# A gated graph network on one core: the opening laid out anew, with two units ahead of the loop

## The chip, the cores and the metric

One NeuronCore of a Trainium2 chip runs the whole kernel. The metric is the device time of one execution in microseconds. Five engines work side by side and order themselves by semaphores alone: TensorE (PE, its weight loads PEld), VectorE (DVE), ScalarE (ACT), GpSimd (POOL) and SyncE (SP, which issues DMAs). Each engine takes its own instructions strictly in the order in which they were written.

## The reference

`x` is 16 graphs of 512 nodes with 256 features; `adj` is one 512 by 512 matrix, used for both directions. Row by row `x` is normalised (mean, variance, eps 1e-5) and passed through relu: that is the first hidden state `h`. Three steps follow:

```python
a_in = adj @ h;  a_out = adj @ h;  av = concat(a_in, a_out)
z  = sigmoid(av @ w3.T + w3_b + h @ u3.T + u3_b)
r  = sigmoid(av @ w4.T + w4_b + h @ u3.T + u3_b)
hv = tanh(av @ w5.T + w5_b + (r*h) @ u5.T + u5_b)
h  = (1 - z) * h + z * hv
```

The result is `x + h`.

## The kernel before

Since both halves of `av` are the same, POOL adds the two halves of w4, w3 and w5 once (`sum_halves`, L326). The 16 graphs go as eight pairs (`p`), two sets (`s`) to a pair. A *unit* `j` (0 to 5) is one step of one set: set `j % 2`, step `j // 2`. All engines have a function `slot(p, j, ...)` that writes out their part of a unit; `pairs` strings them together, partly in a hardware loop over `p`. Unit (0, 0), with the argument `first`, carries the rest of the set-up in its slots.

Every matmul is done in three passes with operands split in a high and a low float32r part (`products`, L346: high by high, high by low, low by high). Who makes the parts: ScalarE copies the high part (`copy`, L494, or `relu`, L497), VectorE subtracts it for the low part (`low`, L602, or `relu_low`, L606).

A unit on TensorE is 84 matmuls of 128x512: `candidate_end` of the unit before (u5, 12), `aggregate` (adjacency, 24: two feature halves `c` by four contraction parts `m` by three passes), `hidden_part` (u3, 12), then w4 (12, onto u3 for the gate r), w3 (12) and w5 (12). PSUM has eight banks: 0, 1 `turned`, 2, 3 `agg_z`, 4, 5 `u_r`, 6, 7 `cand_ps`.

On VectorE a unit is, in this order: new state of the unit before and its block transposes (`new_h`, `turn_blocks`), low parts of the hidden state, a_lo, in some units normalisation, block transposes (`turn_first`) and statistics for the next pair, rh, rh_lo, the sum for z, the low part of the next state by nodes, keep. The hidden state goes from feature rows to node rows through DRAM (`hop`), the first state of a set the other way (`hop_to_features`, DMAs f_bounce and f_feats); the first set of the first pair alone is turned by TensorE (`turn_first`, L359).

The opening, up to unit (0, 0):

- SP issues the loads of x (set 0), adj, u3, w4, x (set 1), w3, w5, u5, then two copies x_in to x_out (`keep_x`). ScalarE's queue issues the five bias loads, each as two rows of 128, into `bias_rows`.
- VectorE takes statistics (L611, L616), POOL adds eps (L320) and raises to the power −1/2 (L322), VectorE normalises (L623); ScalarE and VectorE split both halves of the state (hn_hi, hn_lo); only then do they split the four adjacency banks.
- TensorE waits for adj, turns it (`prepare`, L380: four transposes to a bank, banks 2 to 5), turns the first state, and aggregates half by half: `c` outside, `m` inside. Behind `c` = 0 it turns u3 and w4, behind `c` = 1 w3 and w5 (L392) and, with one more transpose (L452), the bias rows into columns.
- After normalisation POOL sums w4 and w3, then takes set 1's deviation, then sums w5.

`prepare(i)` on TensorE turns item `i` of `PREP` into bank `PREP_BANK[i]`; the function of the same name on ScalarE and VectorE splits it. The semaphores `prep_turned`, `prep_hi` and `prep_lo` count these three steps.

Of the kernel before, what the change touches and what calls it, by code (L numbers as in the profile page):

```python
# [11 lines left out]
P = 128  # L12
# [8 lines left out]
def gated_graph_network(nc, x, adj, w3_w, w3_b, u3_w, u3_b, w4_w, w4_b, w5_w, w5_b, u5_w, u5_b, out):  # L21
# [6 lines left out]
    with ctx:  # L28
# [36 lines left out]
        bias_rows = sb("bias_rows", [5 * C, P])  # L65
# [22 lines left out]
        half_ready, rows_summed, bias_turned = sem("half_ready"), sem("rows_summed"), sem("bias_turned")  # L88
        bias_copied, bias_ready = sem("bias_copied"), sem("bias_ready")
# [35 lines left out]
        PREP_BANK = [2, 3, 4, 5, 6, 7, 6, 7, 6]  # L125
        EARLY = M + 2
# [84 lines left out]
        def _(sp):  # L211
# [56 lines left out]
            def slot(p, j, first, last):  # L268
# [12 lines left out]
                if j == UNITS - 1 and not last:  # L281
                    store_and_refill(p, 0)
# [8 lines left out]
            load_weight("u5", u5_w)  # L291
            for s in range(SETS):
                keep_x(0, s)
# [47 lines left out]
        def _(pe):  # L341
# [29 lines left out]
            def prepare(i):  # L371
# [9 lines left out]
                else:  # L381
# [4 lines left out]
                    if i >= EARLY:  # L386

                        pe.wait_ge(prep_hi, i - 1)
                        pe.wait_ge(prep_lo, i - 1)
# [12 lines left out]
            def aggregate(p, j, first):  # L402
                s = j % SETS
                if j < SETS:
                    pe.wait_ge(first_hi, graph(p, s))
                    pe.wait_ge(first_lo, graph(p, s))
                else:
                    pe.wait_ge(hn_hi_ready, later(p, j))
                    pe.wait_ge(hn_lo_ready, later(p, j))
                if not first:  # L410
                    pe.wait_ge(z_summed, unit(*before(p, j)))
                for c in range(C):
                    cols = slice(c * P, (c + 1) * P)
                    for m in range(M):
                        if first:

                            pe.wait_ge(prep_hi, max(m, c) + 1)
                            pe.wait_ge(prep_lo, max(m, c) + 1)
                        done = products(agg_z[c], [(hn_hi[s][:, m, cols], hn_lo[s][:, m, cols],
                                                    adjT_hi[:, m, :], adjT_lo[:, m, :])],  # L420
                                        start=m == 0, stop=m == M - 1)
                    done.then_inc(agg_done, 1)
                    if first and c == 0:
                        for i in range(M, EARLY):
                            prepare(i)
# [17 lines left out]
            def slot(p, j, first, last):  # L443
# [10 lines left out]
                hidden_part(p, j, first)  # L454
                pe.wait_ge(a_hi_ready, unit(p, j))
                pe.wait_ge(a_lo_ready, unit(p, j))
                if first:
                    pe.wait_ge(prep_hi, EARLY)
                    pe.wait_ge(prep_lo, EARLY)
# [3 lines left out]
                if first:  # L463
                    prepare(len(PREP) - 1)
                    pe.wait_ge(prep_hi, EARLY + 1)
                    pe.wait_ge(prep_lo, EARLY + 1)
# [10 lines left out]
            pe.wait_ge(ident_ready, 1)  # L477
            for m in range(M):
# [8 lines left out]
        def _(act):  # L487
            act.wait_ge(half_ready, 1)
            act.activation(warm[:, :], minus_half[:, 0:1], ACT.Sigmoid)
            for i, b in enumerate(BIASES):  # L490
                act.dma_start(bias_rows[C * i:C * (i + 1), :], b.rearrange("(c p) -> c p", p=P)).then_inc(bias_loaded, 16)

# [5 lines left out]

            def split_first(p, s):
                for t in range(2):  # L500
                    b = parts_of_bank(t)
                    act.wait_ge(normed, graph(p, s, t))
                    relu(hn_hi[s][:, b, :], h_first[s][:, b, :]).then_inc(first_hi, 1)
# [25 lines left out]
            def slot(p, j, first, last):  # L529
# [11 lines left out]
                if first:  # L541
                    for i in range(EARLY, EARLY + 2):
                        prepare(i)
                    act.wait_ge(bias_turned, 1)
                    copy(bias_cols[:, :, :],
                         turned[0][:, 0:5 * C].rearrange("p (b c) -> p b c", c=C)).then_inc(bias_copied, 1)
# [3 lines left out]
                if first:  # L550
                    act.wait_ge(bias_ready, 3)
# [4 lines left out]
                if first:  # L556
                    prepare(len(PREP) - 1)
# [7 lines left out]
                if j == 0:  # L565
# [20 lines left out]
            for i in range(M, EARLY):  # L586
                prepare(i)
# [8 lines left out]
        def _(dve):  # L596
# [11 lines left out]
            def statistics(p, s):  # L608
# [8 lines left out]
                last.then_inc(stats_ready, 1)  # L617

# [7 lines left out]

            def split_first(p, s):
                for t in range(2):
                    b = parts_of_bank(t)
                    dve.wait_ge(first_hi, graph(p, s, t))  # L630
                    relu_low(hn_lo[s][:, b, :], h_first[s][:, b, :], hn_hi[s][:, b, :]).then_inc(first_lo, 1)
# [71 lines left out]
            def slot(p, j, first, last):  # L703
                s = j % SETS
                if not first:
                    q = before(p, j)
                    for c in range(C):
                        new_h(*q, c)
                        turn_blocks(*q, c)
                    if q[1] < UNITS - SETS:  # L710
# [6 lines left out]
                if first:  # L717
                    for i in range(EARLY, EARLY + 2):
                        prepare(i)
                    dve.wait_ge(bias_copied, 1)  # L720
                    for g, (b0, b1) in enumerate(((1, 0), (2, 0), (3, 4))):
                        dve.tensor_tensor(gate_bias[:, g, :], bias_cols[:, b0, :], bias_cols[:, b1, :],
                                          ALU.add).then_inc(bias_ready, 1)
                    normalise(0, 1)
# [6 lines left out]
                if first:  # L731
                    prepare(len(PREP) - 1)
# [13 lines left out]
                if j == 0:  # L746
                    take_first(p, 1)
                    if not first:
                        add_x(p - 1, 1)
# [13 lines left out]
            split_first(0, 0)  # L763
            for m in range(M):
                prepare(m)
            take_first_turned()
            statistics(0, 1)
            for i in range(M, EARLY):
                prepare(i)
# [30 lines left out]
```

## Time and profile before

| | |
|---|---|
| median of 3 runs | 937.93 us (937.83 to 937.98) |
| the profiled execution's own time | 938.42 us |
| its span, first to last instruction | 936.6 us |
| PE busy | 923.3 us, 99% of the span |
| DVE busy | 703.5 us, 75% |
| ACT busy | 492.6 us, 53% |
| POOL busy | 29.5 us, 3% |
| mean DMA rate | 100 GB/s, 93.53 MB |

Busy shares are taken over the span. TensorE's matmuls are pipelined, so their durations overlap: a matmul of 128x512 is listed with 0.39 us, while the next starts sooner. The profiled execution is 0.49 us longer than the median of the timed runs; the 1.8 us between its own time and its span lie outside the first and last instruction.

### The profile page before, as it was taken

The numbers are of one execution on the slowest core, as the hardware profiler recorded it, in microseconds if no ns is written. First come the engines' busy times: TensorE is split into PE (matmuls) and PEld (weight loads), VectorE is DVE, ScalarE is ACT, GpSimd is POOL, SyncE is SP. The second block draws the span as 40 slices with busy tenths as digits, with TensorE's granted clock in tenths as the row PEclk, the third lists the DMA queues.
The fourth block names the chain that finished last, engine by engine and source line by source line (L and its number), as shares of the span: only waits on it lengthen the run. The fifth ranks groups of instructions, "written<-read, shape, count | busy, mean of one in ns | idle before, by whom it ended". The sixth has DMA issues, their size and how long they took to land.

```text
span 936.6 us, 11934 instructions
## 1 busy us (share of the span) xinstructions
PE 923.3 (99%) x4085; PEld 764.5 (82%) x4085; DVE 703.5 (75%) x1227; ACT 492.6 (53%) x813; POOL 29.5 (3%) x42
## 2 busy tenths in 40 slices
PE   6999999999999999999999999999999999999997
PEld 5888888888888888888888888888888888888886
DVE  6777877688776787777877778776887579876765
ACT  4654455554555456545555456545554455555543
POOL 3000000000000000000000010000000000000000
PEclk9999999999999999999999999999999999999999
DMA  6221342213422133222332322323233222331112
GB/s 224 91 91 45 110 152 99 90 45 121 147 90 90 67 130 116 90 103 76 112 112 89 119 83 96 128 90 112 89 112 122 79 91 90 128 123 64 46 45 90
DMA packets 54162, 93.53 MB, mean 100 GB/s; under 512 B 5882, under 2 KB 39172, under 8 KB 54020
## 3 DMA queue, kind: packets, MB, share of 16 engines
q1 hardware_dynamic: 54128, 93.35, 27.7%
q8 instruction: 8, 0.13, 0.1%
q14 instruction: 6, 0.05, 0.0%
q10 hardware_dynamic: 20, 0.01, 0.0%
HBM read 44.05 MB, written 40.89 MB: 91 GB/s over the span
## 4 chain that ended last, share of the span: by engine, by line
PE 97%; DVE 1%; issue 1%; POOL 0%; ACT 0%; DMA 0%; POOLq 0%; DVEq 0%
PE bank L346 97%; DVE adjT_lo L602 0%; DVE hn_lo L606 0%; DVE h_last L678 0%; DVE cand L676 0%; DVE stats L611 0%; POOL w_rows L326 0%; DVE hf_lo L606 0%; POOL rstd L322 0%; PE bank L392 0%; DVE x_out L684 0%; DVE h_first L623 0%; DMA x_in<-in_x 0%; ACT cand L591 0%; ACT hn_hi L497 0%
## 5 line engine op out<-in xcount | busy, mean ns | idle before, releaser
L735 DVE TENSOR_TENSOR rh<-r_buf,hf 128x512 f32<-128x512 f32 x96 | 65.7, 689 | 135.0 <-ACT r_buf L554 135.0
L346 PE MATMUL bank<-adjT_hi,hn_hi 128*128 128x512 f32 x384 | 149.5, 389 | 0.8 <-DVE adjT_lo L602 0.8
L346 PE MATMUL bank<-adjT_hi,hn_lo 128*128 128x512 f32 x384 | 149.4, 389 | 0.0
L346 PE MATMUL bank<-adjT_lo,hn_hi 128*128 128x512 f32 x384 | 149.4, 389 | 0.0
L579 ACT ACTIVATE cand<-bank,gate_bias 128x512 f32<-128x512 f32 x94 | 64.8, 690 | 100.6 <-PE bank L346 100.6
L494 ACT ACTIVATE a_hi<-bank 128x512 fp32r<-128x512 f32 x96 | 56.9, 593 | 109.3 <-PE bank L346 109.2
L554 ACT ACTIVATE r_buf<-bank,gate_bias 128x512 f32<-128x512 f32 x96 | 66.2, 690 | 68.8 <-PE bank L346 68.8
L602 DVE TENSOR_TENSOR a_lo<-bank,a_hi 128x512 fp32r<-128x512 f32 x96 | 65.4, 682 | 43.6 <-ACT a_hi L494 43.6
L494 ACT ACTIVATE u_kept<-bank 128x512 f32<-128x512 f32 x96 | 57.5, 599 | 73.4 <-PE bank L346 73.4
L346 PEld LDWEIGHTS bank<-adjT_hi,hn_hi 128*128 128x128 f32 x384 | 72.1, 188 | 15.9 <-issue 1.0
L346 PEld LDWEIGHTS bank<-adjT_hi,hn_lo 128*128 128x128 f32 x384 | 72.1, 188 | 15.0
L346 PEld LDWEIGHTS bank<-adjT_lo,hn_hi 128*128 128x128 f32 x384 | 72.1, 188 | 14.9
L691 DVE TENSOR_TENSOR cand<-z_buf,cand 128x512 f32<-128x512 f32 x94 | 62.8, 669 | 27.9 <-ACT cand L579 27.9
L346 PE MATMUL bank<-hf_hi,u3T_hi 128*128 128x512 f32 x192 | 74.8, 390 | 0.0
L346 PE MATMUL bank<-a_hi,w3T_hi 128*128 128x512 f32 x192 | 74.8, 389 | 0.0
L346 PE MATMUL bank<-a_hi,w3T_lo 128*128 128x512 f32 x192 | 74.7, 389 | 0.0
L346 PE MATMUL bank<-hf_hi,u3T_lo 128*128 128x512 f32 x192 | 74.7, 389 | 0.0
L346 PE MATMUL bank<-a_lo,w3T_hi 128*128 128x512 f32 x192 | 74.7, 389 | 0.0
L346 PE MATMUL bank<-a_hi,w4T_lo 128*128 128x512 f32 x192 | 74.7, 389 | 0.0
L346 PE MATMUL bank<-hf_lo,u3T_hi 128*128 128x512 f32 x192 | 74.7, 389 | 0.0
L346 PE MATMUL bank<-a_hi,w4T_hi 128*128 128x512 f32 x192 | 74.7, 389 | 0.0
L346 PE MATMUL bank<-a_lo,w4T_hi 128*128 128x512 f32 x192 | 74.7, 389 | 0.0
(88 smaller groups left out, 1847.4 us busy)
## 6 DMA issues: line engine op xcount, KB each, us to landing
h_bounce<-h_blocks SPq DMA_DIRECT2D x47, 512.0 KB, 2.6
h_nodes<-h_bounce SPq DMA_DIRECT2D x188, 128.0 KB, 2.8
x_in<-in_x SPq DMA_DIRECT2D x16, 512.0 KB, 4.6
x_out<-x_in SPq DMA_DIRECT2D x16, 512.0 KB, 2.9
f_bounce<-f_blocks SPq DMA_DIRECT2D x15, 512.0 KB, 2.6
f_feats<-f_bounce SPq DMA_DIRECT2D x60, 128.0 KB, 2.8
out<-x_out SPq DMA_DIRECT2D x14, 512.0 KB, 2.7
w_rows<-in_L_gnn_w_w SPq DMA_DIRECT2D x3, 512.0 KB, 8.3
```

Source lines behind the costliest of these rows:

```text
L346: last = pe.matmul(dst[:, :], w, m, start=start and i == 0, stop=stop and i == len(passes) - 1, skip_group_check=onto)
L494: return act.activation(dst, src, ACT.Copy)
L554: act.activation(r_buf[:, c, :], u_r[c][:, :], ACT.Sigmoid, bias=gate_bias[:, 0, c:c + 1]).then_inc(r_ready, 1)
L579: act.activation(cand[:, c, :], cand_ps[c][:, :], ACT.Tanh, bias=gate_bias[:, 2, c:c + 1]).then_inc(cand_ready, 1)
L602: return dve.tensor_tensor(dst, src, f32(hi), ALU.subtract)
L691: dve.tensor_tensor(cand[:, c, :], z_buf[:, c, :], cand[:, c, :], ALU.mult).then_inc(zc_ready, 1)
L735: dve.tensor_tensor(rh[:, c, :], r_buf[:, c, :], hf[s][:, c, :], ALU.mult).then_inc(rh_ready, 1)
```

## The change

The loop's edges move: units (0, 0) and (0, 1) stand ahead of the loop, which then runs from unit 2 of a pair to unit 1 of the next, and the last four units stand behind it. Before, one unit stood ahead and five behind.

TensorE begins with 28 transposes of the identity into bank 0, which nothing reads. The adjacency goes to banks 4 to 7, and each weight's `prepare` waits for the item that used its bank (`BANK_FREE`). The first aggregation runs with the contraction part `m` outside and the feature half `c` inside; u3 is turned between parts 1 and 2, w4 behind the aggregation, w3 and w5 behind the hidden part, u5 behind w4's matmuls.

ScalarE and VectorE split half 0 of the first state, adjacency 0 and 1, half 1, adjacency 2 and 3. The eps is added by VectorE, in `statistics`, in every pair. POOL starts the weight sums when both first_lo halves are done, and does all three before set 1's deviation. VectorE's statistics of set 1 move from ahead of the first unit to behind a_lo in it. `take_first(0, 1)` moves from unit (0, 0) to (0, 1) on ScalarE and VectorE. The bias columns are loaded directly as columns, by SP.

```diff
-        PREP_BANK = [2, 3, 4, 5, 6, 7, 6, 7, 6]
-        EARLY = M + 2
+        PREP_BANK = [4, 5, 6, 7, 4, 6, 7, 6, 7]
+        BANK_FREE = {M: 1, M + 1: 3, M + 2: 4, M + 3: M + 2, M + 4: M + 3}
+        WARMING = 28
...
-            slot(0, 0, True, False)
+            for j in range(SETS):
+                slot(0, j, True, False)
             with eng.Fori(0, PAIRS - 1) as p:
-                for j in range(1, UNITS):
+                for j in range(SETS, UNITS):
                     slot(p, j, False, False)
-                slot(p + 1, 0, False, False)
-            for j in range(1, UNITS):
+                for j in range(SETS):
+                    slot(p + 1, j, False, False)
+            for j in range(SETS, UNITS):
                 slot(PAIRS - 1, j, False, True)
...
             load_weight("u5", u5_w)
+            for i, b in enumerate(BIASES):
+                sp.dma_start(bias_cols[:, i, :], b.rearrange("(c p) -> p c", p=P),
+                             allow_slow_non_contiguous=True).then_inc(bias_loaded, 16)
...
             def inverse_deviation(p, s):
-                pool.wait_ge(stats_ready, once(p, s))
-                pool.sem_inc(pool_passed, 1)
-                pool.tensor_scalar(var_eps[:, :], mean_var[s][:, :, 1], EPS, None, ALU.add).then_inc(eps_added, 1)
                 pool.wait_ge(eps_added, once(p, s))
...
             inverse_deviation(0, 0)
-            pool.wait_ge(normed, 2)
+            pool.wait_ge(first_lo, 2)
             sum_halves("w4")
             sum_halves("w3")
+            sum_halves("w5")
             inverse_deviation(0, 1)
-            sum_halves("w5")
...
+                def block(c, m):
                     cols = slice(c * P, (c + 1) * P)
+                    return products(agg_z[c], [(hn_hi[s][:, m, cols], hn_lo[s][:, m, cols],
+                                                adjT_hi[:, m, :], adjT_lo[:, m, :])],
+                                    start=m == 0, stop=m == M - 1)
+
+                if first:
                     for m in range(M):
+                        if m == M // 2:
+                            prepare(M)
+                            pe.wait_ge(first_hi, graph(0, 0))
+                            pe.wait_ge(first_lo, graph(0, 0))
+                        pe.wait_ge(prep_hi, m + 1)
+                        pe.wait_ge(prep_lo, m + 1)
+                        for c in range(C):
+                            done = block(c, m)
+                            if m == M - 1:
+                                done.then_inc(agg_done, 1)
+                    return
...
                 aggregate(p, j, first)
                 if first:
-                    for i in range(EARLY, EARLY + 2):
-                        prepare(i)
-                    pe.wait_ge(bias_loaded, 16 * len(BIASES))
-                    pe.wait_ge(hf0_lo_ready, graph(0, 0))
-                    pe.transpose(turned[0][:, 0:5 * C], bias_rows[:, :],
-                                 ident[0:5 * C, 0:5 * C]).then_inc(bias_turned, 1)
+                    prepare(M + 1)
                 hidden_part(p, j, first)
+                if first:
+                    prepare(M + 2)
+                    prepare(M + 3)
...
             pe.wait_ge(ident_ready, 1)
+            for _ in range(WARMING):
+                pe.transpose(turned[0][:, 0:P], ident[:, :], ident[:, :])
...
-            split_first(0, 0)
-            for m in range(M):
-                prepare(m)
+            split_half(0, 0, 0)
+            prepare(0)
+            prepare(1)
+            split_half(0, 0, 1)
+            prepare(2)
+            prepare(3)
             take_first_turned()
-            for i in range(M, EARLY):
-                prepare(i)
+            prepare(M)
+            prepare(M + 1)
...
                     last = dve.bn_aggr(mean_var[s][:, m, :], stats[:, m, :])
                 last.then_inc(stats_ready, 1)
+                dve.wait_ge(stats_ready, once(p, s))
+                dve.tensor_scalar(var_eps[:, :], mean_var[s][:, :, 1], EPS, None, ALU.add).then_inc(eps_added, 1)
...
                         new_h(*q, c)
                         turn_blocks(*q, c)
+                    if opening:
+                        take_first(0, 1)
...
                 if first:
-                    for i in range(EARLY, EARLY + 2):
-                        prepare(i)
-                    dve.wait_ge(bias_copied, 1)
+                    statistics(0, 1)
+                    dve.wait_ge(bias_loaded, 16 * len(BIASES))
                     for g, (b0, b1) in enumerate(((1, 0), (2, 0), (3, 4))):
                         dve.tensor_tensor(gate_bias[:, g, :], bias_cols[:, b0, :], bias_cols[:, b1, :],
                                           ALU.add).then_inc(bias_ready, 1)
+                    prepare(M + 2)
+                    prepare(M + 3)
                     normalise(0, 1)
                     turn_first(0, 1, fresh=True)
```

The order `split_half`, `prepare` of ScalarE stands on VectorE in the same way, where `statistics(0, 1)` is taken out of it. In unit (0, 0) ScalarE has `prepare(M + 2)` and `prepare(M + 3)` behind the two u_kept copies, and `prepare(M + 4)` behind the two r gates; TensorE has `prepare(M + 4)` between w4 and w3.

## Rows read from the trace of the kernel before

**Rows 1.** TensorE's waits, whole run: us in total, times, longest.

```profile
PE bank L380 <- DMA adj_rows<-in_adj: 7.1, 1, 7.1
...
PE bank L346 <- DVE adjT_lo L602: 0.8, 1, 0.8
PE bank L392 <- POOL w_rows L326: 0.5, 1, 0.5
```

**Rows 2.** The chain of waits: start us, us, what.

```profile
27.19 901.72 PE bank L346 x3978
```

**Rows 3.** Timeline, TensorE: start, us, what, count, idle time before and its releaser.

```profile
7.13 3.66 PE L380 MATMUL bank<-ident,adj_rows 128*128 128x128 f32 x16 [7.13 <-DMA adj_rows<-in_adj]
10.59 1.32 PE L359 MATMUL bank<-ident,h_first 128*128 128x128 f32 x8
12.73 0.47 PE L346 MATMUL bank<-adjT_hi,hn_hi 128*128 128x512 f32 x1 [0.82 <-DVE adjT_lo L602]
...
15.54 0.60 PE L392 MATMUL bank<-ident,u_rows 128*128 128x128 f32 x4
...
16.33 0.48 PE L346 MATMUL bank<-adjT_hi,hn_hi 128*128 128x512 f32 x1
...
35.22 0.39 PE L346 MATMUL bank<-adjT_hi,hn_hi 128*128 128x512 f32 x1
```

**Rows 4.** Timeline, POOL, 6.5 to 12 us.

```profile
6.79 0.23 POOL L320 TENSOR_SCALAR var_eps<-mean_var 128x4 f32<-128x4 f32 x1 [5.32 <-issue]
7.10 1.04 POOL L322 TENSOR_TENSOR rstd<-var_eps,minus_half 128x4 f32<-128x4 f32 x1
9.64 1.79 POOL L326 TENSOR_TENSOR w_rows<-w_rows 128x512 f32<-128x512 f32 x1 [1.50 <-DVE h_first L623]
```

**Rows 5.** Timeline, VectorE, 9.5 to 14.5 us.

```profile
9.61 0.69 DVE L606 SCALAR_TENSOR_TENSOR hn_lo<-h_first,hn_hi 128x512 fp32r<-128x512 f32 x1
10.26 1.72 DVE L606 SCALAR_TENSOR_TENSOR hn_lo<-h_first,hn_hi 128x512 fp32r<-128x512 f32 x1
11.91 2.47 DVE L602 TENSOR_TENSOR adjT_lo<-bank,adjT_hi 128x512 fp32r<-128x512 f32 x4
```

**Rows 6.** Timeline, VectorE, 15.5 to 41.5 us.

```profile
15.50 1.39 DVE L611 BATCH_NORM_STATS2 stats<-x_in 128x6 f32<-128x256 f32 x4
17.03 0.38 DVE L616 BATCH_NORM_AGGREGATE mean_var<-stats 128x2 f32<-128x6 f32 x4
...
22.19 0.29 DVE L722 TENSOR_TENSOR gate_bias<-bias_cols 128x2 f32<-128x2 f32 x3
22.40 1.38 DVE L623 TENSOR_SCALAR h_first<-x_in,mean_var,rstd 128x256 f32<-128x256 f32 x4
23.70 1.30 DVE L639 STREAM_TRANSPOSE f_blocks<-h_first 128x512 f32<-128x512 f32 x2
28.00 0.69 DVE L602 TENSOR_TENSOR u5T_lo<-bank,u5T_hi 128x512 fp32r<-128x512 f32 x1 [3.01 <-ACT u5T_hi L494]
...
33.60 1.43 DVE L602 TENSOR_TENSOR hf_lo<-hf,hf_hi 128x512 fp32r<-128x512 f32 x2
...
36.17 0.69 DVE L691 TENSOR_TENSOR cand<-z_buf,cand 128x512 f32<-128x512 f32 x1
...
40.30 1.25 DVE L602 TENSOR_TENSOR hf_lo<-hf,hf_hi 128x512 fp32r<-128x512 f32 x2
```

**Rows 7.** Timeline, ScalarE, 8.9 to 12.2 us.

```profile
8.95 1.28 ACT L497 ACTIVATE hn_hi<-h_first 128x512 fp32r<-128x512 f32 x2 [6.72 <-DVE h_first L623]
10.13 2.04 ACT L494 ACTIVATE adjT_hi<-bank 128x512 fp32r<-128x512 f32 x4
```

**Rows 8.** One half-microsecond window: busy per engine, PEclk, DMA share, GB/s.

```profile
16.00:16.50 0.50, 0.50 (x7) 0.50 (x6) 0.50 (x3) 0.32 (x1) 0.00 (x0) 1.00 0.19 74
```

**Rows 9.** Timeline, SP's queue and ScalarE, around the first feature hop.

```profile
27.87 1.76 SPq L265 DMA_DIRECT2D f_feats<-f_bounce  x4
...
32.10 0.63 ACT L497 ACTIVATE hf<-f_feats 128x512 f32<-128x512 f32 x1 [0.51 <-DMA f_feats<-f_bounce]
```

More of the change, by code:

```diff
@@ L266, in hop_to_features, with slot @@
                                  rows[f]).then_inc(feats_landed, 16)
-            def slot(p, j, first, last):
+            def slot(p, j, opening, last):
+                first = opening and j == 0
                 if first:
@@ L385, in prepare @@
                         pe.wait_ge(w_loaded[name], 16)
-                    if i >= EARLY:
-                        pe.wait_ge(prep_hi, i - 1)
-                        pe.wait_ge(prep_lo, i - 1)
+                    done_with = BANK_FREE[i]
+                    pe.wait_ge(prep_hi, done_with)
+                    pe.wait_ge(prep_lo, done_with)
                     for i_c in range(C):
@@ L403, in aggregate @@
                 s = j % SETS
-                if j < SETS:
+                if first:
+                    pe.wait_ge(first_hi, graph(0, 0, 0))
+                    pe.wait_ge(first_lo, graph(0, 0, 0))
+                elif j < SETS:
                     pe.wait_ge(first_hi, graph(p, s))
@@ L411, in aggregate @@
                     pe.wait_ge(z_summed, unit(*before(p, j)))
+                def block(c, m):
+                    cols = slice(c * P, (c + 1) * P)
+                    return products(agg_z[c], [(hn_hi[s][:, m, cols], hn_lo[s][:, m, cols],
+                                                adjT_hi[:, m, :], adjT_lo[:, m, :])],
+                                    start=m == 0, stop=m == M - 1)
+                if first:
+                    for m in range(M):
+                        if m == M // 2:
[9 more added lines that the diff above has]
+                    return
                 for c in range(C):
-                    cols = slice(c * P, (c + 1) * P)
                     for m in range(M):
[L415 to L421, printed above, removed]
+                        done = block(c, m)
                     done.then_inc(agg_done, 1)
-                    if first and c == 0:
-                        for i in range(M, EARLY):
-                            prepare(i)
             def hidden_part(p, j, first):
@@ L441, in hidden_part, with slot @@
                     linear("u3", u_r[c], c, hf_hi[s], hf_lo[s]).then_inc(u_done, 1)
-            def slot(p, j, first, last):
+            def slot(p, j, opening, last):
+                first = opening and j == 0
                 if not first:
@@ L447, in slot @@
                 if first:
[L448 to L453 removed]
+                    prepare(M + 1)
                 hidden_part(p, j, first)
+                if first:
+                    prepare(M + 2)
+                    prepare(M + 3)
                 pe.wait_ge(a_hi_ready, unit(p, j))
                 pe.wait_ge(a_lo_ready, unit(p, j))
[L457 to L459 removed]
                 for c in range(C):
@@ L497, in relu, with split_half @@
                 return act.activation(dst, src, ACT.Relu)
+            def split_half(p, s, t):
+                b = parts_of_bank(t)
+                act.wait_ge(normed, graph(p, s, t))
+                relu(hn_hi[s][:, b, :], h_first[s][:, b, :]).then_inc(first_hi, 1)
             def split_first(p, s):
                 for t in range(2):
-                    b = parts_of_bank(t)
-                    act.wait_ge(normed, graph(p, s, t))
-                    relu(hn_hi[s][:, b, :], h_first[s][:, b, :]).then_inc(first_hi, 1)
+                    split_half(p, s, t)
             def take_first_turned():
@@ L527, in prepare, with slot @@
                 copy(prep_parts(i)[0], bank[PREP_BANK[i]][:, :]).then_inc(prep_hi, 1)
-            def slot(p, j, first, last):
+            def slot(p, j, opening, last):
+                first = opening and j == 0
                 s = j % SETS
@@ L540, in slot @@
                     copy(a_hi[:, c, :], agg_z[c][:, :]).then_inc(a_hi_ready, 1)
-                if first:
-                    for i in range(EARLY, EARLY + 2):
-                        prepare(i)
-                    act.wait_ge(bias_turned, 1)
-                    copy(bias_cols[:, :, :],
-                         turned[0][:, 0:5 * C].rearrange("p (b c) -> p b c", c=C)).then_inc(bias_copied, 1)
                 for c in range(C):
@@ L556, in slot @@
                 if first:
-                    prepare(len(PREP) - 1)
+                    prepare(M + 4)
                 for c in range(C):
@@ L564, in slot @@
                     split_first(0, 1)
-                if j == 0:
+                if j == 0 and not first:
                     take_first(p, 1)
@@ L625, in normalise, with split_half @@
                     last.then_inc(normed, 1)
+            def split_half(p, s, t):
+                b = parts_of_bank(t)
+                dve.wait_ge(first_hi, graph(p, s, t))
+                relu_low(hn_lo[s][:, b, :], h_first[s][:, b, :], hn_hi[s][:, b, :]).then_inc(first_lo, 1)
             def split_first(p, s):
                 for t in range(2):
-                    b = parts_of_bank(t)
-                    dve.wait_ge(first_hi, graph(p, s, t))
-                    relu_low(hn_lo[s][:, b, :], h_first[s][:, b, :], hn_hi[s][:, b, :]).then_inc(first_lo, 1)
+                    split_half(p, s, t)
             def turn_first(p, s, fresh=False):
@@ L701, in turn_blocks, with slot @@
                               src[:, c, :].rearrange("p (m q i) -> p m q i", m=M, i=32)).then_inc(blocks_turned, 1)
-            def slot(p, j, first, last):
+            def slot(p, j, opening, last):
+                first = opening and j == 0
                 s = j % SETS
@@ L709, in slot @@
                         turn_blocks(*q, c)
+                    if opening:
+                        take_first(0, 1)
                     if q[1] < UNITS - SETS:
@@ L723, in slot @@
                                           ALU.add).then_inc(bias_ready, 1)
+                    prepare(M + 2)
+                    prepare(M + 3)
                     normalise(0, 1)
@@ L731, in slot @@
                 if first:
-                    prepare(len(PREP) - 1)
+                    prepare(M + 4)
                 for c in range(C):
@@ L745, in slot @@
                     split_first(0, 1)
-                if j == 0:
+                if j == 0 and not first:
                     take_first(p, 1)
-                    if not first:
-                        add_x(p - 1, 1)
+                    add_x(p - 1, 1)
                 if j == UNITS - 1:
@@ L762, in _ @@
             normalise(0, 0)
-            split_first(0, 0)
-            for m in range(M):
-                prepare(m)
+            split_half(0, 0, 0)
+            prepare(0)
+            prepare(1)
+            split_half(0, 0, 1)
+            prepare(2)
+            prepare(3)
             take_first_turned()
-            statistics(0, 1)
-            for i in range(M, EARLY):
-                prepare(i)
+            prepare(M)
+            prepare(M + 1)
             pairs(dve, slot)
```

15 lines of the change are left out of this document (3 added, 12 removed).

## The prediction, made before the change was run

> **What bounds the kernel now.** I read the profile page first (engine shares), then the waits of TensorE over the whole run, then the chain of waits, and then the timeline of each engine over the first 41 us. In the list of TensorE's waits the reader is to see that only the opening is in it: 7.1 us for the adjacency, 0.8 us for the first low part of it, 0.5 us for POOL's weight sum (besides 1.9 us in the tail, which is not touched) [rows 1]. From 27.19 us the chain is one unbroken piece of TensorE, 901.72 us for 3978 matmuls, 0.2267 us each [rows 2]. So the loop and everything in it runs at TensorE's pace. What the change does to the time is how much earlier (or later) that unbroken stream stands, and nothing else: I follow TensorE to the first matmul of the second unit's "hidden part" (u3 of set 1), where in the kernel before the stream is closed already. The second unit's aggregation starts at 35.22 [rows 3] and is 24 matmuls, 5.44 us, so that point is 40.66 us before. I look for it after.
>
> **Why the first aggregation waits until 12.73.** Its first matmul was released by VectorE's first adjT_lo [rows 3], and VectorE came late to that because of hn_lo: the first took 0.69 us, the second 1.72 us, beside POOL's sum of w4 from 9.64 to 11.43 [rows 4, 5]. The Trainium skill (SBUF — State Buffer, Who interferes with whom) says that a VectorE instruction with two SBUF inputs and a GpSimd instruction that reads SBUF exclude each other for a whole instruction; the trace agrees (1.72 against 0.69 us), and the rule bears on rival 1 too.
>
> **The change part by part.**
>
> *Variance plus eps on VectorE.* POOL's var_eps and its hand-over cost 0.31 us (6.79 to 7.10) [rows 4]. In its place VectorE waits for its own bn_aggr, 0.14 us as between bn_stats and bn_aggr (16.89 to 17.03), and does a tiny operation, 0.10 us as gate_bias, 0.29 for three [rows 6]. Gain 0.07; I take 0.1 (0 to 0.3). Normalisation, the first hn_hi among it, moves from 8.95 to 8.85 [rows 7].
>
> *Halves in a new order, POOL behind first_lo.* ScalarE: hn_hi 8.85 to 9.49; the next instruction starts 0.59 behind (8.95, 10.13 for two) and adjT_hi takes 0.60 [rows 7]: ready at 10.04. VectorE: hn_lo 9.51 to 10.18, its next instruction 0.60 behind the start (four adjT_lo in 2.47) [rows 5], so adjT_lo 0 from 10.11 to 10.78. TensorE followed by 0.15 us before (11.91 + 0.67 to 12.73), so it starts at 10.93 instead of 12.73: 1.8 us (1.4 to 2.1). The later blocks don't bind: hn_lo 1 and adjT_lo 2, 3 end before 13.3, and TensorE wants them from 14.1 on, since contraction part 0 now serves both feature halves.
>
> *Warming.* 28 transposes from about 1.5 us. The sixteen adjacency transposes run 7.13 to 10.59, 0.216 us each; the u3 and w4 transposes, eight, run 15.54 to 16.33, 0.10 each [rows 3]: the 1.2 and the 2.4 GHz level (the granted-clock column reads 1.00 in a row such as [rows 8], so the pace has to tell). 28 by 0.216 is at most 6.05 us, done by 7.6. I price it at nothing: even at the slow pace bank k of the adjacency is turned by 8.3, 9.2, 10.0, 10.9, and ScalarE takes them at 9.4, 9.9, 11.0, 11.5. It secures the pace of the first matmuls, no more. The Trainium skill (TensorE: Matmul & The Clock Gate, Part 4: PE-mode transpose) says that transpose-mode work does not engage the faster clock. The trace disagrees: from 7.13 to 11.91 the engine ran transposes alone, and the next twelve matmuls, 12.73 to 15.54, took 2.81 us, full pace [rows 3].
>
> *TensorE's list in the first unit.* Twelve matmuls behind a switch take 2.81 (12.73 to 15.54), twelve without 2.72; four weight transposes 0.40 (eight in 0.79) [rows 3]. So: 10.93; two adjacency parts to 13.74; u3 turned 14.14; two parts 16.95; w4 turned 17.35; u3 20.16; w3 and w5 turned 20.95; w4 23.76; u5 turned 24.16; w3 26.97; w5 29.69; u5 32.41; aggregation of unit 1 37.85. The POOL sums of w4, w3, w5 now run from 12.0 to at most 17.4 (three by 1.79) and are wanted at 16.95 and 20.16, so the 0.5 us wait of [rows 1] is gone, and the bias transposes with it. If nothing else bound, the gain would be 40.66 − 37.85 = 2.8 us.
>
> *What is late next: VectorE's queue.* It stands idle from about 15.6 until w4 is turned (16.95 + 0.64, and 0.60 for ScalarE's copy): w4T_lo starts at 18.2. From there VectorE has no gap: w4T_lo and two a_lo, 3 by 0.60, to 20.02; the statistics of set 1, put in here now, 1.91 (15.50 to 17.41), then 0.14 and var_eps 0.10, to 22.17; three gate_bias 0.21 (22.19 to 22.40), to 22.38; w3T_lo and w5T_lo 1.20, to 23.58; normalisation and block transposes 2.52 (22.40 to 25.00, overlapping 0.08), to 26.10 [rows 6]. Then u5T_lo, and from it to the first cand the same instructions as before without two hf_lo: 36.17 − 28.00 − (1.43 − 0.08) = 6.82, to 32.92; both new states with their block transposes 4.13 (36.17 to 40.30), to 37.05; two hf_lo 1.25, to 38.30 [rows 6]. Plus 0.15, TensorE may start set 1's hidden part at 38.45: it wants it at 37.85 and waits 0.6 us. On the way u5T_lo (26.79 + 0.15) and the second rh_lo (estimated 3.3 us behind u5T_lo's start, five instructions 0.60 apart and one wait: 29.4 + 0.15) reach TensorE just in time for 26.97 and 29.69, so those margins of 0.03 and 0.15 are no cover: what VectorE loses, TensorE loses. Take_first moved out of ScalarE's unit 0 needs the feature hop, which landed 7.1 us after the block transposes (25.00 to 32.10) [rows 6, 9], now 33.2, and its four copies are done by 35.5, ahead of VectorE's turn at 37.0.
>
> *Bias columns.* Five DMAs of single elements, moved from ScalarE's queue to SP's behind all weights and ahead of the x copies. Wanted at 22.17. No row shows single elements. Lower bound: nothing (hidden). Upper: begun only when loads and copies are done (DMA share falls to 0.19 at 16.0 to 16.5 [rows 8]), and one after the other, each as long as one of the four f_feats: 27.87 to 32.10 less three issues of 0.44 is 2.9, five are 14.5, to 30.9 [rows 9]: 8.7 us late. Four of one queue did land 4.2 us after the first's issue; five at that take 4.7, to 21. I take 0, by that row. The x copies behind them are wanted a hundred microseconds later.
>
> *Loop and other edges.* Two units ahead of the loop, the same number of units in all: nothing, since TensorE showed no wait at any loop edge [rows 2]. In the loop VectorE gets 0.24 us more at two units of six, under a stream that never waited for it; bounds 0 to 3.4 us (seven passes, twice 0.24) were it all to show, taken 0 by [rows 2].
>
> **Sum.** 40.66 − 38.45 = 2.2 us. The profiled execution takes 938.42 (span 936.6 and 1.8 around), so 936.2; the median of the runs is 0.49 lower, 937.93, so 935.7. Own range of this case: −0.6 us if VectorE makes up the wait, ±0.3 for the first matmul, +0.5 for small hand-overs on VectorE: 935.0 to 936.3.
>
> **Rivals.**
> 1. *VectorE's queue gives most of it back.* gate_bias reads two SBUF inputs and meets POOL's power of 1.04 us [rows 4] (22.3 to 23.3); held for its whole length VectorE slips 1.0, and so does the stream: 936.7. For it: hn_lo was held just so [rows 5]. Against: by the sum gate_bias is through as the power begins. Biases that land by 24 do the same (22.17 to 24: 1.8, 937.5).
> 2. *The bias columns land very late.* They stand in front of w3T_lo, w5T_lo, the normalisation and u5T_lo in VectorE's queue, so TensorE stops at w3 or w5. From a landing at 24.4 the gain is gone, from 26.3 on the kernel is slower than before by over 0.2%; at the upper bound 935.7 + 8.7 = 944.4. Against it: the four f_feats overlapped [rows 9].
> 3. *Transposes don't warm.* The first matmuls at half pace for as long as the slow stretch of before at most, 7.13 to about 11 [rows 3]: 3.9 us at half, 1.95 lost: 937.6. Only the Trainium skill's sentence above speaks for it.
> 4. *The gain isn't there:* adjT_lo or first_lo waits as before, TensorE starts near 12.5: VectorE's later chain shifts with it, 937.3.
>
> **How the numbers follow.** Forecast 0.62; rival 1 0.20, of which a sixth still ends below 936.05; rival 2 0.08; rival 3 0.04; rival 4 0.06. 0.2% is 1.88 us, about what a measurement of this kernel can tell from no change: faster means under 936.05, slower over 939.8. The forecast's own range crosses 936.05 at its upper end (a tenth of it). Faster 0.56 + 0.03 + some of a better case, 0.61; slower from rival 2, 0.07; within, 0.32. Range 934.8 to 937.2: the gain of 2.8 us and 0.3 at the lower end, rival 1 and half of 3 and 4 at the upper.
>
> **What would show it.** First aggregation matmul near 10.9 released by adjT_lo; second hn_lo at 0.7 us; no wait for w_rows; gate_bias near 22.2 without a wait for a DMA; set 1's hidden part near 38.4, released by hf_lo, the only wait of TensorE between the two. Wrong if gate_bias waits on the bias columns, if the first matmuls stand 0.4 us apart, or if TensorE waits again in the loop.

## The result and the profile after

The changed kernel takes 935.5 us (median of 11 runs, 935.42 to 935.86) against 937.93 us before: ratio 0.9975, 95% interval 0.9965 to 0.9984, 2.43 us less. The forecast was 935.7.

| | before | after |
|---|---|---|
| the profiled execution's own time | 938.42 us | 935.58 us |
| its span | 936.6 us | 933.8 us |
| PE busy | 923.3 us (99%) | 927.2 us (99%) |
| DVE busy | 703.5 us (75%) | 704.6 us (75%) |
| ACT busy | 492.6 us (53%) | 492.1 us (53%) |
| POOL busy | 29.5 us (3%) | 23.3 us (2%) |
| mean DMA rate | 100 GB/s, 93.53 MB | 100 GB/s, 93.55 MB |

TensorE's waits over the whole run, changed kernel (us in total, times, longest; it answers to [rows 1]):

```profile
PE bank L370 <- DVE h_last L695: 1.9, 2, 1.0
PE bank L487 <- POOL ident L319: 1.5, 1, 1.5
PE bank L349 <- issue: 0.2, 1, 0.2
```

The waits for the adjacency, for adjT_lo and for POOL's weight sum are gone from the list. What is left in the opening is the identity, and 0.2 us that the list puts down to no releaser. The chain of waits shows the unbroken stream, which stood at 27.19 in [rows 2], begin anew at set 1's hidden part:

```profile
37.55 0.17 issue
37.72 888.37 PE bank L349 x3918
```

The timeline of TensorE in the opening (answers to [rows 3]):

```profile
1.54 5.96 PE L487 MATMUL bank<-ident 128*128 128x128 f32 x28 [1.54 <-POOL ident L319]
7.34 2.09 PE L383 MATMUL bank<-ident,adj_rows 128*128 128x128 f32 x16
9.26 1.04 PE L362 MATMUL bank<-ident,h_first 128*128 128x128 f32 x8
10.39 0.47 PE L349 MATMUL bank<-adjT_hi,hn_hi 128*128 128x512 f32 x1
...
37.16 0.39 PE L349 MATMUL bank<-adjT_hi,hn_lo 128*128 128x512 f32 x1
37.72 0.47 PE L349 MATMUL bank<-hf_hi,u3T_hi 128*128 128x512 f32 x1 [0.17 <-issue]
```

The adjacency's sixteen transposes now take 2.09 us instead of 3.66, and the first aggregation matmul starts at 10.39. The last matmul of the second aggregation starts at 37.16, so the next was due at 37.39; it came at 37.72, 0.33 us late. VectorE's timeline shows why the first is early and the second late (answers to [rows 5] and [rows 6]):

```profile
4.17 1.41 DVE L623 BATCH_NORM_STATS2 stats<-x_in 128x6 f32<-128x256 f32 x4 [4.17 <-DMA x_in<-in_x]
...
8.95 0.69 DVE L618 SCALAR_TENSOR_TENSOR hn_lo<-h_first,hn_hi 128x512 fp32r<-128x512 f32 x1
9.56 1.28 DVE L614 TENSOR_TENSOR adjT_lo<-bank,adjT_hi 128x512 fp32r<-128x512 f32 x2
10.76 0.68 DVE L618 SCALAR_TENSOR_TENSOR hn_lo<-h_first,hn_hi 128x512 fp32r<-128x512 f32 x1
...
17.72 0.69 DVE L614 TENSOR_TENSOR w4T_lo<-bank,w4T_hi 128x512 fp32r<-128x512 f32 x1 [2.52 <-ACT w4T_hi L501]
...
21.55 0.29 DVE L741 TENSOR_TENSOR gate_bias<-bias_cols 128x2 f32<-128x2 f32 x3
...
32.24 0.68 DVE L708 TENSOR_TENSOR cand<-z_buf,cand 128x512 f32<-128x512 f32 x1
...
36.37 2.45 DVE L614 TENSOR_TENSOR hf_lo<-hf,hf_hi 128x512 fp32r<-128x512 f32 x4
```

The second hn_lo takes 0.68 us (1.72 before). The first adjT_lo ends near 10.24 (9.56 and 0.68), and TensorE follows by 0.15 as it did before. Its own transposes end only just ahead of that, so the list of waits names no wait there. gate_bias has no idle time in front of it, so the bias columns were there. From w4T_lo at 17.72 VectorE has no gap above 0.1 us until hf_lo. Of the four hf_lo, the first two are set 1's; at 0.60 us apart the second ends near 37.6, and TensorE goes on at 37.72.

### The profile page after: what moved, and what is told of

It reads as the page before. It is cut to its first block, busy times and chain, and to the rows that moved or that the text cites. A ratio compares the mean times of both kernels' runs of the same rounds, so it can differ in the third digit from the quotient of the medians.

```text
span 933.8 us, 11967 instructions
## 1 busy us (share of the span) xinstructions
PE 927.2 (99%) x4112; PEld 768.0 (82%) x4112; DVE 704.6 (75%) x1243; ACT 492.1 (53%) x812; POOL 23.3 (2%) x26
## 2 busy tenths in 40 slices
DMA packets 55503, 93.55 MB, mean 100 GB/s; under 512 B 7232, under 2 KB 40512, under 8 KB 55360
## 4 chain that ended last, share of the span: by engine, by line
PE 99%; DVE 0%; issue 0%; ACT 0%; POOL 0%; POOLq 0%; DVEq 0%
PE bank L349 98%; PE bank L487 1%; PE bank L394 0%; PE bank L383 0%; DVE h_last L695 0%; DVE cand L693 0%; DVE x_out L701 0%; PE bank L362 0%; ACT cand L603 0%; PE bank L370 0%; POOL ident L319 0%; POOL ident L316 0%; POOLq L319 0%; POOL minus_half L317 0%; DVEq L692 0%
```

## The experiments

Times are medians of runs timed beside the kernel before on the same chip (937.89 to 938.01 us in the three groups, which ran on three chips). The 95% interval of a ratio to the kernel before is 0.09 to 0.12% to either side, about 0.9 to 1.1 us. A smaller difference rests on the traces, and on whether the ranges of the runs overlap.

**1. Without the warming.**

```diff
-        WARMING = 28
+        WARMING = 0
```

> The changed kernel without its 28 warming transposes. Theory on record (the adjacency banks are turned in time even at the slow pace, so the warming is worth nothing by itself): within 0.2 us of the changed kernel, 935.5. Rival (the first state's eight transposes stand behind the adjacency on TensorE, and the prediction left them out of that step): adjacency 7.1 to 10.6 at 0.216 us each, first state to 11.5 or 12.3, first aggregation matmul near 11.6 to 12.3 instead of 10.39, loss 1.2 to 1.9 us, 936.7 to 937.4.

Measured: 937.07 us (936.0 to 937.55), 1.57 above the changed kernel. TensorE's timeline:

```profile
7.01 3.66 PE L383 MATMUL bank<-ident,adj_rows 128*128 128x128 f32 x16 [7.01 <-DMA adj_rows<-in_adj]
10.47 1.34 PE L362 MATMUL bank<-ident,h_first 128*128 128x128 f32 x8
11.56 0.48 PE L349 MATMUL bank<-adjT_hi,hn_hi 128*128 128x512 f32 x1
```

The rival was right and the price on record wrong. Nothing released the first matmul at 11.56; it stood behind TensorE's own twenty-four transposes, most of them at the slow pace. In this profile that is 1.17 us later than in the changed kernel; the runs spread over 1.5 us, where the changed kernel's spread over 0.4.

**2. The kernel before, POOL behind first_lo.**

```diff
-            pool.wait_ge(normed, 2)
+            pool.wait_ge(first_lo, 2)
```

> The kernel before with one edit: POOL starts the weight sums when both first_lo halves are done. Theory (the second hn_lo of before was held by POOL's sum): second hn_lo 0.7 instead of 1.72 us, first aggregation matmul near 11.6 instead of 12.73, and TensorE still waits some 0.5 us for the sum of w5: gain 1.1 us, 936.8. Rival (the hold-up is something else in the opening, or what is won is lost again in the wait for w5, which grows): 937.4 to 937.9.

Measured: 937.21 us (937.11 to 937.33), a gain of 0.80, between the two times expected; the runs don't overlap with those of the kernel before (937.87 to 938.28). The second hn_lo is no longer held (1.34 us for both). But the way to the gain is not the one expected. TensorE's first matmul stands behind its own transposes (no releaser) and begins slowly:

```profile
10.38 1.92 PE L359 MATMUL bank<-ident,h_first 128*128 128x128 f32 x8
11.95 0.74 PE L346 MATMUL bank<-adjT_hi,hn_hi 128*128 128x512 f32 x1
```

What went is the wait for w5's sum: of the opening, the list of TensorE's waits now names the adjacency alone (6.9 us). In the kernel before, the chain of waits over the first 40 us runs not through the first aggregation at all, but from the held hn_lo through adjT_lo into these pieces:

```profile
14.38 1.20 DVE hf_lo L606 x2
15.57 1.33 DVE stats L611 x4
...
17.92 0.09 POOL rstd L322
...
18.94 1.28 POOL w_rows L326
...
20.26 0.66 PE bank L392 x4
```

Each of these waited for the one before, so the hold-up of hn_lo came through to w5's sum, and TensorE waited there. The 0.8 us in front of the first aggregation were partly slack, since TensorE waited 0.5 us again at w5.

**3. The kernel before, warming alone.**

```diff
             pe.wait_ge(ident_ready, 1)
+            for _ in range(28):
+                pe.transpose(turned[0][:, 0:P], ident[:, :], ident[:, :])
```

> The kernel before with the 28 warming transposes alone. Theory (its first aggregation waits for VectorE's held second hn_lo, not for TensorE's pace): no change within 0.3 us, 937.9. Rival (the warming carries most of the gain, since the changed kernel without it lost 1.6 of 2.4 us): 936.4.

Measured: 938.89 us (937.83 to 939.75): in the median about 1 us slower than before, in none of the ways expected. The runs scatter, and some are as fast as the kernel before (interval of the ratio 0.9998 to 1.0016), so the loss is not there in every run. The profiled one took the median time. TensorE's timeline, and windows over it (width, busy of PE, PEld, DVE, ACT, POOL, then the granted clock, DMA share, GB/s):

```profile
12.04 0.47 PE L346 MATMUL bank<-adjT_hi,hn_hi 128*128 128x512 f32 x1 [2.01 <-DVE adjT_lo L604]
...
14.12 0.63 PE L346 MATMUL bank<-adjT_lo,hn_hi 128*128 128x512 f32 x1
14.55 0.63 PE L346 MATMUL bank<-adjT_hi,hn_lo 128*128 128x512 f32 x1
```
```profile
10.04:12.04 2.00, 0.00 (x0) 0.03 (x1) 2.00 (x3) 2.00 (x5) 1.20 (x2) 1.00 1.07 311
12.04:13.00 0.96, 0.95 (x4) 0.83 (x5) 0.96 (x2) 0.96 (x3) 0.80 (x1) 1.00 0.87 222
...
14.00:15.00 1.00, 1.00 (x4) 0.71 (x4) 1.00 (x3) 0.00 (x0) 0.00 (x0) 0.50 1.04 426
```

TensorE was through with its transposes early and stood 2.01 us until adjT_lo. Some 1.3 us after it resumed, the granted clock fell to 0.50 (1.2 GHz), and matmuls stood 0.43 us apart until 16.26. The first twelve took 4.22 us instead of 2.81 [rows 3]; of these 1.4 us about 0.5 came back, since the wait for w5's sum is gone from the list. So in this execution the warming is paid back with interest, because TensorE must pause behind it.

**4. The kernel before, warming and POOL behind first_lo.** The edits of 2 and 3 together.

> The kernel before with both: warming transposes, and POOL behind first_lo. POOL's wait alone brought 0.8 us and left TensorE's first aggregation matmul at 11.95, behind its own slow transposes, when VectorE's adjT_lo was done at 11.14. Theory (the two limits stand one behind the other, so each edit pays only with the other): first matmul near 11.3, gain over before 1.1 to 1.5 us, 936.5 to 936.9. Rival (they only add): 0.8 plus what warming alone brings, 937.2.

Measured: 937.25 us (937.09 to 938.13), a gain of 0.68, not to be told from that of POOL's wait alone. The first matmul did move to 11.18, at full pace, but the list of waits shows where it went:

```profile
PE bank L346 <- ACT adjT_hi L496: 1.0, 1, 1.0
PE bank L392 <- POOL w_rows L326: 0.8, 1, 0.8
```

The first of these two waits is really one for VectorE. The first matmul asks only for the first adjT_hi, done near 10.2, and for the first adjT_lo, which ends near 11.03; TensorE follows by 0.15. The list names the third adjT_hi, which happens to end at that moment. My theory (each pays only with the other) falls; the wait for w5's sum takes all that TensorE won in front.

**5. The kernel before, both and the sum of w5 first.** The edits of 4, and:

```diff
             sum_halves("w3")
-            inverse_deviation(0, 1)
             sum_halves("w5")
+            inverse_deviation(0, 1)
```

> The kernel before with three edits: warming, POOL behind first_lo, and the sum of w5 ahead of set 1's deviation. With the first two, TensorE still waited 0.8 us for the sum of w5 (18.2 to 19.0), which stands behind VectorE's statistics and POOL's power. Theory (three limits in series: the held hn_lo, TensorE's slow transposes, the sum of w5): that wait goes too, gain over before 1.4 to 1.6 us, 936.4. Rival (another wait takes its place, VectorE's w5T_lo or a_lo): 937.1.

Measured: 936.34 us (936.01 to 936.47), a gain of 1.55, as expected. In the opening only the identity and the wait that the list puts down to adjT_hi are left (again the first adjT_lo: 10.27 and 0.68, and 0.15):

```profile
PE bank L346 <- ACT adjT_hi L496: 1.0, 1, 1.0
```

The step from 0.68 to 1.55 is the order of w5's sum alone. Three limits stood in series in the kernel before, and the one that ended last took what the others gave. How much of it needs the warming is not shown, as the order of w5's sum was not run without it.

**6. The changed kernel, halves ahead of the adjacency.** ScalarE and VectorE:

```diff
-            split_half(0, 0, 0)
-            prepare(0)
-            prepare(1)
-            split_half(0, 0, 1)
-            prepare(2)
-            prepare(3)
+            split_first(0, 0)
+            for m in range(M):
+                prepare(m)
```

> The changed kernel with both halves of the first state split ahead of the adjacency again, on ScalarE and VectorE. Theory (the second hn_hi and hn_lo stand ahead of the first adjacency block again, 0.6 us each, partly side by side): first aggregation matmul 0.5 to 0.6 us later, 10.9, and all behind it: 936.0. Rival (TensorE is itself busy until 10.1, so most of it is hidden): 935.6.

Measured: 936.27 us (936.09 to 936.5), 0.77 slower than the changed kernel; the first matmul at 11.01:

```profile
11.01 0.47 PE L349 MATMUL bank<-adjT_hi,hn_hi 128*128 128x512 f32 x1 [0.99 <-ACT adjT_hi L501]
```
```profile
10.18 2.48 DVE L611 TENSOR_TENSOR adjT_lo<-bank,adjT_hi 128x512 fp32r<-128x512 f32 x4
```

Here too the first adjT_lo is what TensorE waited for (10.18 and 0.68, and 0.15). It starts at 10.18 instead of 9.56, behind both hn_lo. The theory holds, a little above its size (0.62 us on the first matmul).

**7. The changed kernel, feature half outside.** The first aggregation with `for c` around `for m`, and `prepare(M)` behind `c` = 0.

> The changed kernel with the first aggregation half by half again (feature half outside, contraction part inside, u3 turned between the halves). Theory (adjT_lo 2 ends at 12.04, and the first half now wants it at 11.8): TensorE waits 0.4 us once, everything behind is 0.4 later, 935.9. Rival (the order carries more, as two adjacency blocks are wanted in 0.7 us instead of 1.4): 936.5.

Measured: 936.02 us (935.88 to 936.3), 0.52 slower. TensorE waits twice for an adjT_lo:

```profile
10.22 0.47 PE L349 MATMUL bank<-adjT_hi,hn_hi 128*128 128x512 f32 x1 [0.34 <-DVE adjT_lo L614]
...
12.01 0.47 PE L349 MATMUL bank<-adjT_hi,hn_hi 128*128 128x512 f32 x1 [0.16 <-DVE adjT_lo L614]
```

The first wait is not the work of the edit: TensorE was through with its transposes a little earlier in this profile, and experiments 8 and 12, with the order of the change, have it too (0.20 and 0.34). The second is: the third adjacency block was due at 11.69 and came at 12.01. As expected, the order by contraction part gives VectorE time for that block.

**8. The changed kernel, POOL started at normed.**

```diff
-            pool.wait_ge(first_lo, 2)
+            pool.wait_ge(normed, 2)
```

> The changed kernel with POOL's weight sums started at the second normed half again, not behind first_lo. Theory (since two adjacency blocks, which read one operand from PSUM, now stand between the two hn_lo, POOL's first sum runs beside them and is over when the second hn_lo comes): within 0.15 us, 935.5, that is the wait is worth nothing in the new order. Rival (the sum holds one of the two hn_lo for up to a microsecond as before): 936.0 to 936.5.

Measured: 935.48 us (935.39 to 935.62): no difference. POOL's first sum, which w4's landing let go at 9.19, ran beside the two adjT_lo, and the second hn_lo, starting as the sum ended, was not held:

```profile
9.19 1.42 POOL L329 TENSOR_TENSOR w_rows<-w_rows 128x512 f32<-128x512 f32 x1 [1.88 <-DMA w_rows<-in_L_gnn_w_w]
```
```profile
9.39 1.28 DVE L614 TENSOR_TENSOR adjT_lo<-bank,adjT_hi 128x512 fp32r<-128x512 f32 x2
10.58 0.68 DVE L618 SCALAR_TENSOR_TENSOR hn_lo<-h_first,hn_hi 128x512 fp32r<-128x512 f32 x1
```

Worth 0.8 us in the old order, nothing in the new one. Where a sum and the second hn_lo met, VectorE stood (1.72 us [rows 5]); beside the two adjT_lo, which have one operand in PSUM, it didn't (1.28 us for both, as in the changed kernel).

**9. The changed kernel, eps added on POOL.** `inverse_deviation` and `statistics` as in the kernel before.

> The changed kernel with the addition of eps back on POOL. Theory (the prediction's term of 0.1; from bn_aggr's end to the power it was 0.51 us before and is 0.35 now): 0.1 to 0.2 us slower, 935.65. Rival (hidden by TensorE, or by VectorE's shorter queue): 935.4 to 935.5.

Measured: 935.87 us (935.63 to 936.0), 0.37 slower, more than either time expected; the ranges of the two kernels overlap. From the landing of x to normalisation it took 3.52 us (4.17 to 7.69) against 3.35 in the changed kernel; these 0.17 are the term. A second place shows it again: VectorE stands in front of set 1's normalisation until POOL's power is done.

```profile
23.16 1.38 DVE L638 TENSOR_SCALAR h_first<-x_in,mean_var,rstd 128x256 f32<-128x256 f32 x4 [0.20 <-POOL rstd L328]
```

Set 1's hidden part starts at 37.92 instead of 37.72, so the trace accounts for 0.20 of the 0.37; the rest stays open. (In this profile the warming also ended later, and the adjacency's transposes started at 7.55 instead of 7.34.)

**10. The kernel before, loop edges alone.** `pairs` as in the change, with `first` for unit (0, 0) only; take_first stays in unit 0.

> The kernel before with the loop's edges moved only: two units ahead of the loop, the loop from unit 2 to unit 1 of the next pair, four units behind; take_first stays in unit 0. Theory (TensorE waits at no loop edge): no change within 0.2 us, 937.9. Rival (the edge itself costs or saves time): 0.5 us or more either way.

Measured: 937.92 us (937.71 to 938.09), no change. The edges themselves cost and save nothing.

**11. The changed kernel, take_first(0, 1) back in unit 0.** Two units still stand ahead of the loop; on ScalarE and VectorE:

```diff
-                    if opening:
-                        take_first(0, 1)
...
-                if j == 0 and not first:
+                if j == 0:
                     take_first(p, 1)
```

> The changed kernel with take_first(0, 1) back in unit (0, 0), ahead of z and keep on ScalarE and VectorE; the two units ahead of the loop stay. Theory (VectorE's queue is full from w4T_lo on, and the features land near 32.7): VectorE stands until 33.9, a_lo of unit (0, 1) ends near 43.3 instead of 40.0, TensorE waits some 3 us ahead of w4: 938.4, the whole gain lost. Rival (the wait is hidden as it was before, since only what TensorE needs next counts): 935.2 to 935.5.

Measured: 940.57 us (940.04 to 941.56), 5.1 slower than the changed kernel, 2.6 slower than before. The wait has the expected place and length, and the loss is larger than it. TensorE's list of waits, its timeline and the windows behind it:

```profile
PE bank L349 <- DVE a_lo L612: 3.3, 1, 3.3
```
```profile
43.56 0.47 PE L349 MATMUL bank<-a_hi,w4T_hi 128*128 128x512 f32 x1 [3.35 <-DVE a_lo L612]
```
```profile
43.50:44.50 1.00, 0.94 (x4) 0.84 (x5) 0.00 (x0) 0.00 (x0) 0.00 (x0) 1.00 0.00 0
44.50:47.50 3.00, 3.00 (x8) 2.32 (x8) 0.69 (x1) 0.69 (x1) 0.00 (x0) 0.50 0.54 152
```

Behind a pause of 3.35 us the granted clock fell to 0.50 again, and eight matmuls took 0.2 us more each, 1.6 us together. Moving take_first is the part of "two units ahead of the loop" that counts: VectorE's queue was full, and in its old place take_first held it for a DMA.

**12. The changed kernel, statistics earlier.** VectorE alone:

```diff
                 if first:
-                    statistics(0, 1)
                     dve.wait_ge(bias_loaded, 16 * len(BIASES))
...
             prepare(M)
+            statistics(0, 1)
             prepare(M + 1)
             pairs(dve, slot)
```

> The changed kernel with the statistics of set 1 moved on VectorE from behind a_lo to between u3T_lo and w4T_lo, where VectorE stands idle for 2.5 us. Theory (in the changed kernel VectorE's queue from w4T_lo to hf_lo is what TensorE waits for at set 1's hidden part): that wait goes, the hidden part follows the aggregation without a pause, gain 0.3 to 0.4 us, 935.1. Rival (the pause of 0.33 us is TensorE's own switch and not a wait): no change, 935.5.

Measured: 935.14 us (935.1 to 935.19), 0.36 faster than the changed kernel, without overlap of the runs, and 0.9969 (0.9957 to 0.9981) of the kernel before. The 0.2 us of `issue` at the hidden part are no longer in the list of waits; it has the tail, the identity and this:

```profile
PE bank L349 <- DVE adjT_lo L614: 0.3, 1, 0.3
```

In the chain of waits the unbroken stream now begins ahead of the hidden part:

```profile
23.87 901.75 PE bank L349 x3978
```

So the last wait of the opening was VectorE's queue, and this version beats both kernels.

## Why the prediction was right, and where it was not

*The sum.* It put set 1's hidden part at 38.45 and the gain at 2.2 us; the trace shows 37.72, and the median 2.43. The difference in position is mostly a late x: in the profiled execution of before x landed at 4.66, in the others here between 3.98 and 4.26. That 0.49 (4.66 to 4.17) fits what that execution was longer than the median, which the sum had taken off the time but not off the positions. With it off, the steps read: first aggregation 10.44 forecast, 10.39 measured; w4T_lo 17.71 and 17.72; second unit's hidden part due 37.36 and 37.39, started 37.96 and 37.72.

*VectorE's queue as the next limit* is shown by the trace and by experiment 12. Its wait was 0.33 instead of 0.6 us: from w4T_lo to the second set's hf_lo VectorE needed 19.9 us (17.72 to 37.62), the sum had 20.1, and TensorE followed by 0.1 instead of 0.15.

*The warming, priced at nothing, is the step that failed.* It asked only whether each adjacency bank is turned in time for ScalarE, and left out the first state's eight transposes, which stand behind the sixteen on the same engine, ahead of the first aggregation. The price is 1.57 us (experiment 1), since the first matmul then stands at 11.56. The total didn't suffer because the warming was in the kernel, and the sum started from VectorE. That was luck in part: the first matmul could keep VectorE's time only at TensorE's fast pace, and the step had held that nothing hung on the pace. With it, the transposes were through by 10.30, just in time. That adjT_lo set the start, as forecast, is shown by experiment 12: there TensorE waits 0.34 us for it and starts at the same 10.39. Rival 3, that transposes don't warm, fell: the adjacency's transposes after the warming ran in 2.09 instead of 3.66 us. The rule cited there of the Trainium skill (TensorE: Matmul & The Clock Gate, Part 4: PE-mode transpose), that transpose-mode work does not engage the faster clock, is contradicted by these rows too.

*POOL behind first_lo.* That POOL's sum held the second hn_lo was right, and experiment 2 gives the edit 0.8 us in the kernel before. That it binds through the first aggregation is not what the chain of the kernel before shows: there it came through w5's sum (experiments 2 and 4). And in the new order this edit is worth nothing (experiment 8); what pays there is the interleaving (0.77) and the order by contraction part (0.52).

*Eps on VectorE*, 0.1 in the sum, is 0.17 at normalisation, 0.20 at set 1's hidden part and 0.37 in the time. *Loop edges*, nothing, right (experiment 10). VectorE's 0.24 us more in the loop, bounded by 3.4 us, cost nothing either: from 37.72 on the changed kernel's stream is unbroken. *Take_first* was counted as harmless in its new place, which held; that its old place would have cost 5.1 us was not in the sum.

*The bias columns* were there in time. In the changed kernel the DMA engines come to rest at 16 us and move nothing until 20, as its windows show (the first two stand here); gate_bias starts at 21.55:

```profile
15.00:16.00 1.00, 1.00 (x6) 0.78 (x6) 0.20 (x1) 0.00 (x0) 0.33 (x1) 1.00 0.86 352
16.00:17.00 1.00, 1.00 (x8) 0.87 (x7) 0.00 (x0) 0.00 (x0) 0.00 (x0) 1.00 0.00 0
```

So rival 2 had no ground. Of rival 1, gate_bias stood beside the start of POOL's power (21.72) and took 0.29 us as before [rows 6]: not held.

The edits' prices, each undone alone, come to 1.57 + 0.77 + 0.52 + 0.37 + 5.1 us, over three times the gain of 2.43. They overlap, and some only pay for what others would have broken. The bias columns, the choice of banks and, in the changed kernel, the order of the three sums were not undone by themselves.

## What to carry to other kernels

Where one engine is saturated behind an opening, pick one instruction behind the last disturbance and work out when every engine's queue lets it go: that carried the forecast here, while the list of waits named places that were partly slack. When pricing a step by whether its product comes in time, count also what stands behind it on its own engine. Before warming TensorE, see that nothing will make it pause for long afterwards: a pause of 2.01 us cost more than the warming gave (experiment 3), pauses of 1.0 us did not (experiments 4 to 6).

## What the runs showed of the hardware

- The granted clock fell to 0.50 behind pauses of 2.01 us (after transposes alone, experiment 3) and 3.35 us (after matmuls, experiment 11), each time 0.9 to 1.3 us after the work had resumed; matmuls then stood 0.43 us apart, from 13.3 to 16.3 and from 44.6 to 47.6. Behind pauses of 1.0 us (experiments 4 to 6) it did not fall.
- The 28 transposes of the warming, alike in all kernels that have them, took 5.96 us in the changed kernel, but 5.67, 5.13 and 6.21 in experiments 3, 5 and 9: the moment at which the pace rises differs from one profiled execution to another. In the opening the pace has to tell it: the granted-clock column reads 1.00 in experiment 1 too, where the sixteen transposes stand 0.216 us apart.
- SP's queue was slow from about 5 to 10 us. Three DMAs of single elements took it 4.36 us there in the changed kernel, but in the kernel before two x copies took it 5.75 us in the same stretch, so the single elements are not shown to be the reason. SP's timelines, changed kernel and kernel before:

```profile
5.39 4.36 SPq L296 DMA_DIRECT2D bias_cols<-in_L_gnn_w_b  x3
```
```profile
5.00 5.75 SPq L221 DMA_DIRECT2D x_out<-x_in  x2
```
